# Setup of a fused attention and FFN kernel: query rows turned ahead of late weight loads, first halves of nine absorbed groups on ScalarE, GpSimd's fourth rotation ahead of its rests

**Trace summary.** One profiled execution on the slowest core, in us unless ns is written; L12 is line 12 of the kernel. 1 busy time (PEld: TensorE's weight loads), 2 busy tenths in 40 slices (PEclk: granted clock), 3 DMA queues, 4 the chain that ended last, 5 costly groups with the idle time before them and its releaser, 6 DMA issues.

```text
span 2233.8 us, 34898 instructions
## 1 busy us (share of the span) xinstructions
PE 2207.6 (99%) x10977; PEld 1026.5 (46%) x10977; DVE 1558.7 (70%) x3227; ACT 1061.9 (48%) x2336; POOL 1005.2 (45%) x697
## 2 busy tenths in 40 slices
PE   7999999999999999999999999999999999999999
PEld 5444544445444454444544445444454445444454
DVE  7788886777477764777647776587755877467773
ACT  5676664554255542555335553355443554345532
POOL 4657465452355523454244642436334363343322
PEclk9999999999999999999999999999999999999999
DMA  8757425563175631756217561265614664155530
GB/s 264 165 120 148 98 71 133 106 124 56 25 147 105 123 55 29 148 106 123 48 40 146 104 124 29 71 123 108 118 25 102 108 115 95 24 101 109 106 66 19
DMA packets 703800, 219.42 MB, mean 98 GB/s; under 512 B 685520, under 2 KB 685776, under 8 KB 702672
## 3 DMA queue, kind: packets, MB, share of 16 engines
q1 hardware_dynamic: 703696, 218.09, 47.9%
HBM read 40.78 MB, written 8.39 MB: 22 GB/s over the span
## 4 chain that ended last, share of the span: by engine, by line
PE 92%; DVE 4%; ACT 1%; DMA 1%; issue 1%; SPq 1%; POOL 0%; DVEq 0%; ACTq 0%; POOLq 0%
PE bank L821 13%; PE bank L290 11%; PE bank L291 10%; PE bank L292 10%; PE scores L831 7%; PE scores L632 5%; PE scores L292 5%; PE scores L290 5%; PE scores L291 5%; PE bank L643 4%; PE bank L644 4%; PE bank L645 4%; PE scores L629 3%; PE bank L808 1%; PE bank L658 1%; DMA arena<-arena 1%
## 5 line engine op out<-in xcount | busy, mean ns | idle before, releaser
L1650 POOL TENSOR_TENSOR arena<-arena 128x1024 f16<-128x1024 f32 x256 | 545.4, 2131 | 620.7 <-ACT arena L1033 620.6
L1031 ACT ACTIVATE arena<-scores,shift 128x512 f32<-128x512 f32 x512 | 357.5, 698 | 536.5 <-DVE shift L1362 496.3
L1382 DVE SCALAR_TENSOR_TENSOR arena<-bank,rden,arena 128x512 f32<-128x512 f32 x508 | 347.8, 743 | 136.2 <-PE bank L292 136.2
L1360 DVE TENSOR_REDUCE mx<-scores 128x1 f32<-128x512 f32 x512 | 352.5, 689 | 19.9 <-PE scores L292 16.2
L1033 ACT ACTIVATE arena<-scores,shift 128x512 f16<-128x512 f32 x512 | 358.7, 701 | 0.0
L821 PE MATMUL bank<-arena,WFF 128*128 128x512 f16 x1392 | 313.5, 379 | 0.8 <-DVE arena L1534 0.6
L1712 POOL TENSOR_TENSOR arena<-arena 128x512 f16<-128x512 f32 x96 | 114.4, 1191 | 255.5 <-ACT arena L1106 255.5
L821 PEld LDWEIGHTS bank<-arena,WFF 128*128 128x128 f16 x1392 | 135.9, 98 | 164.0 <-DVE arena L1534 2.3
L290 PE MATMUL bank<-WVO,arena 128*128 (+1 forms) x512 | 194.2, 379 | 2.5 <-DVE arena L1163 1.2
L1163 DVE SCALAR_TENSOR_TENSOR arena<-bank,arena 128x512 f16<-128x512 f32 (+1 forms) x263 | 176.2, 670 | 29.0 <-ACT arena L1024 24.4
L632 PE MATMUL scores<-arena 128*128 128x512 f16 x512 | 195.4, 382 | 0.0
(11 more groups left out here) (156 smaller groups left out, 3482.8 us busy)
## 6 DMA issues: line engine op xcount, KB each, us to landing
arena<-arena SPq DMA_TRANSPOSE x712, 3.2
arena<-w_ffn SPq DMA_DIRECT2D x24, 384.0 KB, 3.5
arena<-x SPq DMA_DIRECT2D x8, 1024.0 KB, 5.5
out<-arena SPq DMA_DIRECT2D x32, 256.0 KB, 2.0
arena<-x SPq DMA_DIRECT2D x14, 512.0 KB, 4.5
WVO<-w_o SPq DMA_DIRECT2D x4, 1024.0 KB, 6.0
arena<-w_nope SPq DMA_DIRECT2D x4, 768.0 KB, 14.8
arena<-down_scale SPq DMA_DIRECT2D x8, 256.0 KB, 3.3
```

The lines of the kernel that those rows point to most:

```text
L1031: act.activation(P32[:, t, :], SC[:, t, :], ACT.Exp, scale=EXP_SCALE, bias=shift[:, t:t + 1], accum_out=esum[:, par, t:t + 1]).then_inc(s[ ...
L1360: dve.tensor_reduce(mx[:, t:t + 1], SC[:, t, :], AX_X, ALU.max).then_inc(s["mxr"], 1)
L1382: dve.scalar_tensor_tensor(out=XR[:, t, :], in0=banks[t][:, :], scalar=by[:, t:t + 1], in1=XR[:, t, :], op0=ALU.mult, op1=ALU.add).then_in ...
L1650: pool.tensor_tensor(PL[:, par, two, :], P32[:, two, :], PH[:, par, two, :], ALU.subtract).then_inc(s["pl"], 1)
```

**Old kernel.**

- time, median of 3 runs: 2234.88 us (2234.75 to 2235.04)
- profiled execution, its own time: 2235.61 us
- span of the profile: 2233.8 us
- TensorE busy: 2207.6 us, 99%
- VectorE busy: 1558.7 us, 70%
- ScalarE busy: 1061.9 us, 48%
- GpSimd busy: 1005.2 us, 45%
- mean granted TensorE clock: 0.999

**Task.**

```python
def attention(x):                        # x is the layer-normed input
    q = rmsnorm(x @ wq_a.T, q_norm_w)    # 384 wide
    q = (q @ wq_b.T).reshape(b, s, 16, 192)
    q_nope, q_pe = q[..., :128], rope(q[..., 128:])
    kv = x @ wkv_a.T                     # 192 wide
    kv_c, k_pe = rmsnorm(kv[..., :128], kv_norm_w), rope(kv[..., 128:])
    k_nope, v = split(kv_c @ wkv_b.T)    # 16 heads, 128 + 128
    scores = (q_nope @ k_nope.T + q_pe @ k_pe.T) / sqrt(192)
    return softmax(scores) @ v @ wo.T
x = x + attention(layernorm(x))
h = layernorm(x)
x = x + (silu(h @ fp8(gate) * gs) * (h @ fp8(up) * us)) @ fp8(down) * ds
```

**Change tried.**

- SyncE: only two quarters of the key matrix are loaded at the start; the other two, the value matrix and the first quarter of the output matrix are issued behind the four query transposes, the second quarter of the output matrix behind the first two rope rows. The norm columns get a semaphore of their own. The wait for the fifth rotation stands behind the first rope rows of head 0's step. The setup's query halves lie in a buffer of their own, over `XR`, which is therefore loaded once they are turned.
- TensorE: the first latent goes to a free bank and takes first halves before it waits for second ones; absorbed group 8 is ahead of the second absorption, rotation product 5 ahead of the wait for all copies.
- ScalarE: three latents come before the rope weights, query halves between key latents; it makes the first halves of groups 3 to 11 (3 to 5 from `WST`, the rest from the bank, beside the copy).
- VectorE: norm columns are scaled before the splitting of `w_a`; rope weights are split inside the root and query work; products and splits are reordered.
- GpSimd: it makes second halves only; rotation 3 comes before rests 5 to 11, all of which stand ahead of rotation 4, none within head 1.

```diff
+        QHL_SETUP = carve(o_xr, F16, 2, NT, QL)
...
-            q = [SC[:, t] for t in range(NT)] if setup else list(QBANK)
+            q = [BO] + [SC[:, t] for t in range(1, NT)] if setup else list(QBANK)
...
+        def query_halves(a):
+            return QHL_SETUP if isinstance(a, int) and a == 0 else QHL
...
-            sp.dma_start(ncol[:], norm_cols).then_inc(s["ld_const"], 16)
+            sp.dma_start(ncol[:], norm_cols).then_inc(s["ld_ncol"], 16)
...
-            for q in range(4):
+            def key_matrix(q):
                 sp.dma_start(g_nope[:, 4 * q:4 * q + 4], w_nope[:, 4 * q:4 * q + 4]).then_inc(ld_nope[q], 16)
-            sp.dma_start(g_v, w_v).then_inc(s["ld_v"], 16)
+            key_matrix(0)
+            key_matrix(1)
             def output_matrix(q):
                 sp.dma_start(g_o[:, 4 * q:4 * q + 4], w_o[:, 4 * q:4 * q + 4]).then_inc(ld_o[q], 16)
-            output_matrix(0)
...
+                if first and i == 0:
+                    sp.wait_ge(s["qpel"], N_ROT_FFN)
...
             query_rows(0, 0)
             query_rows(0, 1)
-            output_matrix(1)
+            key_matrix(2)
+            key_matrix(3)
+            sp.dma_start(g_v, w_v).then_inc(s["ld_v"], 16)
+            output_matrix(0)
             key_rows(0)
+            for half in range(2):
+                sp.wait_ge(qt_t[half], 32)
             sp.dma_start(XR, x[0].rearrange("(t p) d -> p t d", p=P)).then_inc(s["ld_res"], 16)
             for c in range(2):
                 sp.dma_start(f_ring[c], w_ffn[:, c * FC:(c + 1) * FC]).then_inc(f_ld[c], 16)
             sp.wait_ge(s["qpel"], NT)
             rope_rows(0, 0)
             rope_rows(1, 1)
+            output_matrix(1)
             output_matrix(2)
             output_matrix(3)
...
+            def first_latent():
+                dst = latent_banks(True)["q"][0][:, 0:QL]
+                pe.wait_ge(s["w_hi"], N_A)
+                pe.wait_ge(s["xth"], 1)
+                for p, q in ((0, 0), (0, 1), (1, 0)):
+                    if q == 1:
+                        pe.wait_ge(s["w_lo"], N_A)
+                    if p == 1:
+                        pe.wait_ge(s["xtl"], 1)
+                    for k in range(NK):
+                        m = pe.matmul(dst, lhsT=XT[:, p, k, tile(0)], rhs=WA[:, q, k, 0:QL],
+                                      start=(k == 0 and p == 0 and q == 0), stop=(k == NK - 1 and p == 1))
+                m.then_inc(s["qkv"], 1)
             def setup_latents():
-                for t in range(NT):
+                first_latent()
+                for t in range(1, NT):
                     pe.wait_ge(s["xth"], t + 1)
                     pe.wait_ge(s["xtl"], t + 1)
                     latent("q", t, True)
                 for t in range(NT):
+                    if t == NT - 1:
+                        pe.wait_ge(s["lat"], 1)
                     latent("k", t, True)
...
                 absorbed_weights(7)
+                absorbed_weights(8)
                 absorb(1, 1)
                 output_weights(1)
-                for m in range(8, N_AB):
+                for m in range(9, N_AB):
                     absorbed_weights(m)
...
                 base = b * NH
                 if first:
                     pe.wait_ge(s["w_lo"], SETUP_N)
+                rotated_ahead(b, N_ROT_FFN)
+                if first:
                     pe.wait_ge(s["ab_cp"], N_AB - N_AB_FIRST)
                 pe.wait_ge(s["kt_t"], b * 32 + 32)
-                rotated_ahead(b, N_ROT_FFN)
                 scores(b, 0, 0)
                 absorb(2, base + 2)
                 for n in range(N_ROT_FFN + 1, N_ROT):
...
-            pe.wait_ge(s["w_lo"], N_A)
             setup_latents()
...
+            def absorbed_first_halves(m):
+                act.wait_ge(s["ab_cp"], m - N_AB_FIRST + 1)
+                act.activation(ab_step(m)[3](0), by_head(WST[:, m % 4, :]), ACT.Copy).then_inc(s["ab_hi"], 1)
+            def absorbed_both(m):
+                act.wait_ge(s["ab_psum"], m + 1)
+                _, _, src, dst, scale = ab_step(m)
+                act.activation(dst(0), by_head(src), ACT.Copy, scale=scale).then_inc(s["ab_hi"], 1)
+                absorbed_copy(m)
...
             def setup_queries_and_keys():
-                for t in range(NT):
-                    queries_hi(0, t)
-                for m in range(N_AB_FIRST):
-                    absorbed_hi(m)
+                absorbed_hi(0)
+                absorbed_copy(3)
+                absorbed_hi(1)
+                absorbed_hi(2)
+                absorbed_copy(4)
+                absorbed_copy(5)
+                kpe_hi(0)
                 for m in range(N_AB_FIRST, 2 * N_AB_FIRST):
-                    absorbed_copy(m)
-                kpe_hi(0)
+                    absorbed_first_halves(m)
                 kv_hi(0)
                 rot_hi(0, 0)
                 rot_hi(0, 1)
                 act.wait_ge(s["kvl"], 1)
                 act.wait_ge(s["kpl"], 1)
                 qa_hi(0, 0)
-                absorbed_copy(6)
+                absorbed_both(6)
                 rot_hi(0, 2)
                 output_hi(0)
-                absorbed_copy(7)
+                absorbed_both(7)
+                absorbed_both(8)
                 rot_hi(0, 3)
                 qa_hi(1, 1)
                 output_hi(1)
-                for m in range(8, N_AB):
-                    absorbed_copy(m)
+                for m in range(9, N_AB):
+                    absorbed_both(m)
                 rot_hi(0, 4)
...
-            act.wait_ge(s["ld_pe"], 16)
-            act.wait_ge(s["c_cols"], 4)
-            for j in range(N_PE):
+            def rope_weights_hi(j):
                 act.activation(WPE[:, 0, j, :], g_pe[:, j, :], ACT.Copy,
                                scale=ncol[:, j:j + 1]).then_inc(s["w_hi"], 1)
-                latent(0, j, True)
-            for i in range(N_PE, 2 * NT):
+            for i in range(3):
                 latent(0, i, True)
+            act.wait_ge(s["ld_pe"], 16)
+            act.wait_ge(s["c_cols"], 2)
+            rope_weights_hi(0)
+            for i in range(3, 6):
+                latent(0, i, True)
+            queries_hi(0, 0)
+            queries_hi(0, 1)
+            latent(0, 6, True)
+            queries_hi(0, 2)
+            queries_hi(0, 3)
+            latent(0, 7, True)
+            act.wait_ge(s["c_cols"], 4)
+            for j in range(1, N_PE):
+                rope_weights_hi(j)
...
+            def rope_weights_lo(j):
+                weights_lo(N_A + j, g_pe[:, j, :], lambda p: WPE[:, p, j, :], ncol[:, j:j + 1])
             def setup_queries_and_keys():
                 setup_roots(0)
+                rope_weights_lo(0)
                 for t in range(NT):
                     queries_lo(0, t)
-                setup_roots(1)
+                setup_roots(1, 0, 4)
+                for j in range(1, N_PE):
+                    rope_weights_lo(j)
                 for m in range(N_AB_FIRST):
                     absorbed_lo(m)
-                for half in range(2):
-                    dve.wait_ge(qt_t[half], 32)
+                setup_roots(1, 4)
                 rot_products(0, 0, SC[:, 0, :])
+                rot_products(0, 1, SC[:, 1, :])
+                rot_products(0, 2, SC[:, 2, :])
+                rot_lo(0, 0)
                 keys_lo(0)
-                rot_products(0, 1, SC[:, 1, :])
-                rot_lo(0, 0)
-                rot_products(0, 2, SC[:, 2, :])
                 rot_lo(0, 1)
+                qa_lo(0, 0)
                 rot_products(0, 3, SC[:, 3, :])
-                qa_lo(0, 0)
                 rot_lo(0, 2)
                 output_lo(0)
                 rot_lo(0, 3)
...
+            dve.wait_ge(s["ld_ncol"], 16)
+            cc = Chain(dve, "c_cols", 0)
+            cc.add(dve.tensor_scalar(ncol[:, 0:NQ], ncol[:, 0:NQ], WS, None, ALU.mult))
+            cc.add(dve.tensor_scalar(ncol[:, NQ:NQ + 1], ncol[:, NQ:NQ + 1], VS, None, ALU.mult))
             for k in range(N_A):
                 weights_lo(k, g_a[:, k, :], lambda p, k=k: WA[:, p, k, :], WS)
             x_lo(0)
-            dve.wait_ge(s["ld_const"], 16 * 5)
-            cc = Chain(dve, "c_cols", 0)
-            cc.add(dve.tensor_scalar(ncol[:, 0:NQ], ncol[:, 0:NQ], WS, None, ALU.mult))
-            cc.add(dve.tensor_scalar(ncol[:, NQ:NQ + 1], ncol[:, NQ:NQ + 1], VS, None, ALU.mult))
+            dve.wait_ge(s["ld_const"], 16 * 4)
             cc.add(dve.scalar_tensor_tensor(out=usc[:], in0=usc[:], scalar=FS / (2 * XS * XS), in1=gsc[:],
                                             op0=ALU.mult, op1=ALU.mult))
             cc.wait()
             cc.link(dve.tensor_scalar(gsc[:], gsc[:], 0.5 / XS, None, ALU.mult))
-            for j in range(N_PE):
-                weights_lo(N_A + j, g_pe[:, j, :], lambda p, j=j: WPE[:, p, j, :], ncol[:, j:j + 1])
...
-            def absorbed_halves(m):
+            def absorbed_rest(m):
                 pool.wait_ge(s["ab_cp"], m - N_AB_FIRST + 1)
```

(50 more changed lines are left out.)

**Effect.** Change in run time: -0.14%.

The changed kernel took 2231.03 us, the median of 20 runs (2229.28 to 2234.29); the kernel before took 2234.72 us, the median of 20 runs (2233.54 to 2235.41). The ratio is 0.9986, with a 95% interval of 0.998 to 0.9992: faster by 0.14%, or 3.69 us. The time lies within 0.3 us of the forecast and in its likeliest class, within 0.2%.

What follows compares the result with a forecast made beforehand. The prediction took TensorE to bound the kernel, busy 2207.6 of 2233.8 us. Four removed start-up waits summed to 3.6 to 4.8 us, taken as 4.1 off 2234.9, predicting 2230.8 us, range 2229.2 to 2233.8.

Steps and rivals of the forecast that it cites:

- likeliest class: Whole kernel's time: within 0.2% of before, chance 0.55; faster by over 0.2% had 0.41, slower 0.04.
- TensorE's waits in the first 85 us are all that the change is worth: TensorE at the start: the gain is only the waits removed there, four waits of together 4.8 to 5.2 us.
- The first latent gives 0.5 to 1.0 us: TensorE before the first latent: starting on first halves removes about 1.0 us; half returns if the clock rises no earlier.
- The 1.1 us for query rows goes: TensorE's wait for turned query rows: latents first and roots after the fourth land half 0 early enough to remove 1.1 us.
- The estimates of 27.3 us for the issue and 33.4 for the end of the six groups: Query transposes issued at about 27.3 us, half 0 landing near 31, before TensorE ends six absorbed groups near 33.4.
- The 1.5 us before the second absorption goes: TensorE before the second head's absorption: earlier query split and an eighth group, 0.9 us more cover, remove 1.5 us.
- Most of the 1.2 us for turned probability rows goes: TensorE's wait at head 0: GpSimd loses nine casts and starts about 4 us earlier, gaining 0.5 to 1.2 us.
- The sum: All four waits: 0.5 to 1.0 + 1.1 + 1.5 + 0.5 to 1.2, or 3.6 to 4.8 us; 4.1 taken.
- The way to a slower kernel: Late loads sharing the key transposes' queue: TensorE waits some 9 us, giving about 2240 us; slower had chance 0.04.

**Why the prediction was right, with all of its four terms mis-sized.**

**The main cause.** TensorE reaches its first rotation product 3.5 us earlier (25.07 to 21.59 us after its first transpose), and the medians differ by 3.69 us. Two parts of the change carry it, as taking each back shows. The first latent follows the input transposes without a stop: with its stop of 1.13 us put back the changed kernel took 2233.32 us instead of 2231.03, which leaves 1.1 to 1.4 us of the gain (the kernel before took 2234.45 us in the same rounds and 2234.72 in the first). And the late loads stand behind the query transposes: with them ahead again the four transposes took 7.71 us to issue instead of 5.39, TensorE stopped for 3.60 us, and the kernel took 2234.58 us, as much as before the change. Neither is worth anything alone: the new first latent in the kernel before gave 2234.29 us (ratio 0.9999), and the moved loads in the kernel before made it 2 us slower (2236.33). The third part is ScalarE's order: it empties the latents at once and makes the query halves between them, so that the query transposes are issued at 25.93 instead of 31.41 us. It was not taken back by itself. Its part is read from the two kernels that keep the old order: the transposes are issued at 30.69 us with the new first latent, behind a stop of TensorE of 2.18 us for ScalarE, and at 30.29 us with the moved loads.

**TensorE's waits in the first 85 us are all that the change is worth.** This step failed: it is not all. From the first transpose to an output product near 90 us the profile is 3.9 us shorter, and TensorE's idle time falls by only 2.1 (4.9 to 2.8). TensorE was nearly as busy before at 15 to 19 us as after, but at half the rate: products of 384 columns started 0.32 us apart, against 0.16. Busy time at a low rate is time to gain, and neither a list of waits nor a busy share shows it. The start-to-start spacing does.

**The first latent gives 0.5 to 1.0 us.** Too small: the first absorbed group, behind all latents, starts 2.9 us earlier after the first transpose. Of that 1.2 us are the stop, 1.4 us are the faster twelve products, and 0.3 us are small gaps. The forecast saw that the rate might rise no earlier, which would have taken gain away, and not that it might rise sooner: it rose 8.1 us after the first transpose before and 4.0 us after it in the changed kernel. How much of this the change causes stays open. In three profiles with a stop of 1.0 to 1.1 us ahead of the first latent the full rate came after 8.1 and 8.8 us and, in the third, between 3.4 and 4.6; in five with a shorter stop or none it came after 3.0 to 5.6 us. So the moment differs by itself by about 2 us (3.0 to 4.9 us where no stop came before it), and the stop fits a later one without deciding it. With the stop filled by useless transposes the twelve products took 1.95 us, with it left empty 3.8, but there the rate had risen before the filler began, and the medians (2232.56 and 2233.32 us) are too near each other. The late rise of the profile of before against the early one of the changed kernel may thus be in part the luck of two executions; the medians of 20 runs each rest less on it.

The profile's PEclk column reads 1.00 through that stretch, so there the level is read from the spacing. By estimate from the gap that the Trainium skill's page "TensorE: Matmul & The Clock Gate", section "Back-to-back issue gap", gives for an isolated product, 384 columns are 320 ns apart at the low level and 162.5 at the high one. The traces agree with both (0.32 and 0.16 us). Elsewhere the column shows the level: after a stop of 2.18 us it fell to 0.50, which is 1.2 GHz of 2.4.

**The 1.1 us for query rows goes.** Right that it goes, but a wait of 0.57 us for the second halves of the rope weights took its place, so the term was worth 0.5 us. The estimates of 27.3 us for the issue and 33.4 for the end of the six groups came out at 25.93 and about 31.5, earlier by about what the first latent gave beyond its forecast. That the issue waits for VectorE's column scaling of 4.50 us was only a small part of it: in the profile of the kernel before with moved loads the scaling took 0.16 us, and ScalarE, in its old order, still idled 5.84 us, for the load of the rope weights, and started on them only 0.9 us sooner after the first transpose. That the place of the loads decides this term was missing from the sum. The forecast took it for a risk alone.

**The 1.5 us before the second absorption goes.** Mostly: 0.3 us was left. But 0.35 us for the first output quarter, which the moved loads bring late, and 0.43 us for turned rope rows are new, so the net is about 0.4 us.

**Most of the 1.2 us for turned probability rows goes.** Wrong: it stayed at 1.17 us. The forecast named three rests more ahead of GpSimd's fifth rotation and gave them too little weight. Seven rests run in a row from 49.60 to 57.90 us; the rotation ends at 59.5, and ScalarE can only then start head 0's probabilities, at 60.06, though the first shift is there at 58.85. With the rotation ahead of the last three rests that wait was gone. It is worth about 0.6 us, by two profiles that reached head 0 at the same time, and its median of 2230.37 us is too near 2231.03 to add to that.

**The sum.** 4.1 us was forecast and 3.69 measured. The near hit is luck in part: it came from errors that cancel. The first latent was undersized by about 2 us, and the other three terms together oversized by about 2.5.

**The way to a slower kernel.** Late loads making TensorE wait some 9 us did not happen here: they were issued from 31.38 us on and landed by 43.10, about as forecast, and cost 0.35 us. The mechanism is real all the same. With the old order of ScalarE the moved loads started at 35.66 us and TensorE waited 2.4 us for the first output quarter.

**What to carry to other kernels.**

In a start-up stretch, read the spacing of equal products as well as the waits: in two of three profiles with a stop of about 1 us just after TensorE begins, the slow products behind it cost more than the stop. Work that can start on half of its operands takes the stop away; whether filler in its place helps is not shown here. Compare the moment at which the rate rises over several executions before crediting it to an edit. When a removed wait does not move the end, look for the next gate at the same meeting point; here TensorE, ScalarE's order and the DMA queues met at one product, and of the two parts tried alone one gave nothing and one made it worse. Urgent small transposes belong ahead of bulk loads only once their inputs are ready early, and loads moved back need their own deadlines checked.

**What the runs showed of the hardware that was not expected.**

A VectorE instruction on 12 elements a partition can take 3 us beside GpSimd. In the changed kernel:

```profile
16.85 3.09 DVE L1668 SCALAR_TENSOR_TENSOR usc<-usc,gsc 128x12 f32<-128x12 f32 x1
...
15.39 4.53 POOL L1789 TENSOR_TENSOR WFF<-WFF,arena 128x2048 f32<-128x2048 f32 x1 [14.94 <-DMA WFF<-w_k]
```

The VectorE instruction ends at 19.94 us, with GpSimd's product (19.92). Before, the column scaling of 3 elements took 4.50 us in the same way. The Trainium skill's page "SBUF — State Buffer" (section "SBUF: two separate sides") says that one pair of ports is locked for a whole instruction between GpSimd and VectorE where the latter runs in a two-port mode or, against a GpSimd instruction that reads SBUF, has two SBUF inputs; both traces agree. Scaling the columns before the product starts, as the change does, took 0.17 us. Which of the two starts first can also turn out by chance: in the kernel before with only its loads moved the scaling came just ahead of GpSimd's product, which started at 16.98 us:

```profile
16.57 0.16 DVE L1603 TENSOR_SCALAR ncol<-ncol 128x3 f32<-128x3 f32 x1
```

TensorE's rate at the start is also a matter of the execution. The full rate came 3.0 to 5.6 us after its first transpose in six profiles and after 8.1 and 8.8 us in two, and these two, as well as one of the six, had a stop of 1.0 to 1.1 us ahead of the first latent.

The changed kernel spreads wider than the one before, 5.0 us against 1.9 over 20 runs each; but in later rounds the kernel before spread over 3.6 us (33 runs). One profile points to a reason for some of it. In the changed kernel with GpSimd's fifth rotation moved ahead of three rests (the profiled execution took 2231.89 us, 1.5 above its median) the weights `w_a` let ScalarE start at 11.01 us instead of 9.90, while the input came earlier. TensorE stopped for 0.49 us before the first latent, which then took 2.8 us. Its first group came 16.60 us after the first transpose, against 15.47 in the changed kernel:

```profile
11.01 2.40 ACT L1189 ACTIVATE WA<-WFF 128x576 f16<-128x576 f32 x4 [8.99 <-DMA WFF<-w_a]
...
14.04 2.81 PE L580 MATMUL bank<-WA,arena 128*128 128x384 f16 x12 [0.49 <-ACT arena L999]
```

So the gain of the first latent seems to hang on which of two loads lands first. It hangs on the rate as well: in the kernel before with the new first latent alone TensorE had no stop there, and the twelve products still took 2.7 us, as the full rate came after 4.9 us instead of 4.0. That these make the whole spread was not tried, and stays open.
